# Rows of split keys and queries kept in HBM in the order of the stack that reads them

## The chip, the cores and the metric

One Trainium2 chip, eight NeuronCores. The batch of 32 is cut into eight parts, and every core runs the same program on four elements of it with no exchange between cores. The time is that of the device, in microseconds, from the slowest core; times named here are medians of several executions, and the profile shows one execution. In a core TensorE (PE) multiplies, VectorE (DVE), ScalarE (ACT) and GpSimd (POOL) do the rest, and SyncE (SP) issues every DMA of this kernel, in one queue.

## The reference

A cross attention and a feed-forward layer, both with a residual sum. Layer norms are without weights.

```python
# x (32, 100, 256), ctx (32, 361, 256), 16 heads of 16, mask all zeros in these inputs
q = layernorm(x)
scores = einsum('bhqd,bhkd->bhqk', heads(q), heads(ctx)) + mask
att = einsum('bhqk,bhkd->bhqd', softmax(scores), heads(ctx))
x = x + relu(merge(att) @ wo_w.T + wo_b)
# FFN: every operand is quantized in blocks of 16 to a grid of eight values and their signs
g = fp4(layernorm(x)) @ fp4(w_gate).T          # (.., 704)
u = fp4(layernorm(x)) @ fp4(w_up).T
x = x + fp4(silu(g) * u) @ fp4(w_down).T
```

Scores have no scale factor and so are large: products of one fp16 rounding would not be exact enough, and the kernel splits queries and keys into a high and a low part in fp16.

## The kernel before

**Work.** A core works on four batch elements, here "batch 0" to "batch 3". Keys arrive transposed: feature on the partitions (two halves of 128), 361 keys along the row. ScalarE rounds them to fp16 (`high_keys`, k_hi), GpSimd takes what is left (`low_keys`, k_lo). Queries are normalized, turned by PE, and split by ScalarE (`high_queries`, q_hi) and VectorE (`low_queries`, q_lo), with a mask that leaves one of the two heads of each group of 32 features. Buffers of the parts alternate between two, so batch 2 writes where batch 0 was, once batch 0 has been spilled.

**Stacks.** A pair of heads needs 32 features. To get hi*hi + hi*lo + lo*hi from one product of 96 rows, the parts are stacked on the partitions: keys as hi, lo, hi; queries as hi, hi, lo. Partition row 96 holds ones (keys) and the negated row maximum (queries), so the scores product subtracts the maximum. Since a stack moves data between partitions, it goes over HBM: a *spill* writes a part from SBUF to the tensors key_rows or query_rows (L246), and *stack* DMAs read it back into partitions 0-31, 32-63 and 64-95 of key_stack or query_stack (L249). There are three slots of stacks; batch 3 takes batch 0's once its scores are done (`slot_free`).

In the kernel before, each part of a batch has its own HBM tensor of [128, 2 halves, n], written as it lies. A stack DMA reads it as 32 partitions by 8 pieces of n values: 722 B a piece for keys, 400 B for queries. Three such DMAs fill the keys of a batch and three the queries.

**Order.** All DMAs stand in SyncE's program in a written order (L292 to L346), each with the wait that its data needs: a wait holds up everything behind it. Loads of x, mask, the three weights and keys come first; spills and stacks of batches 0, 1, 2 follow, with the keys of batch 3, the values and the maxima's row (`stack_max`, L282) between them.

PE's order is also written out (from L1240). `max_scores(b, h)` (L1199, for batch 0 L1204 from the unstacked high parts) makes the raw scores of a head, of which VectorE takes the maximum (L759). After sixteen, `turn_max` turns the maxima and VectorE puts them in fp16 (L764), which `stack_max` copies into row 96. `scores(b, n)` (L1230) then makes the scores transposed, ScalarE takes exponentials (L546), and `attend` (L1128) multiplies with the values (val_ones). Batch 0's maxima don't need stacks; batch 1's wait for batch 1's stacks, and batch 0's scores for batch 0's stacks and for row 96. Between them PE turns the quantized weights (L1076). From about 75 us on the feed-forward part joins in: VectorE, GpSimd and PE quantize, turn and multiply (L1136, `gate_up` and `down`).

Of the kernel before, what the change touches and what calls it, by code (L numbers as in the profile page):

```python
# [14 lines left out]
F16 = mybir.dt.float16  # L15
# [7 lines left out]
L = 361  # L23
# [19 lines left out]
DOWN_TILES = [(part * PART + n, rows) for part in range(PARTS) for n, rows in PART_TILES]  # L43
PAIRS = H // 2


# [22 lines left out]
def xattn_ffn(nc, x, keys_t, values, mask, wo_t_in, w_gate, w_up, w_down, key_rows, query_rows, out):  # L69
    stack = ExitStack()  # L70
    with stack:
# [22 lines left out]
        key_t = [sb(f"key_t{b}", [P, HALVES, L]) for b in range(B)]  # L94
        k_hi = [sb(f"k_hi{i}", [P, HALVES, L], F16) for i in range(2)]
        k_lo = [sb(f"k_lo{i}", [P, HALVES, L], F16) for i in range(2)]
        key_stack = sb("key_stack", [SPLIT_ROWS + 1, STACKS, PAIRS, L], F16)
# [5 lines left out]
        q_norm = sb("q_norm", [S, B, D])  # L103
        q_hi = [sb(f"q_hi{i}", [P, HALVES, 2, S], F16) for i in range(2)]
        q_lo = [sb(f"q_lo{i}", [P, HALVES, 2, S], F16) for i in range(2)]
        query_stack = sb("query_stack", [SPLIT_ROWS + 1, STACKS, PAIRS, 2, S], F16)
# [111 lines left out]

        STACKED = 16 * 3

# [3 lines left out]
        def _(sp):  # L224
# [19 lines left out]

            def spill(src, dst, done):
                sp.dma_start(dst, src).then_inc(done, 16)  # L246

            def stack(src, dst, r, done):
                sp.dma_start(dst[PAIR * r:PAIR * (r + 1)].rearrange("p (k j) n -> p k j n", k=HALVES),  # L249
                             src.rearrange("(j p) k n -> p k j n", j=JS)).then_inc(done, 16)  # L250

            def flat_heads(ap):
                return ap.rearrange("p a c q -> p a (c q)")

            def slot_free(b):
# [4 lines left out]
            def spill_keys(b, part):  # L260
                sp.wait_ge(s[("k_high", "k_low")[part]], b + 1)
                spill((k_hi, k_lo)[part][b % 2][:, :, :], key_rows[b][part], k_spilled[b][part])

            def stack_keys(b, part):
                slot_free(b)
                sp.wait_ge(k_spilled[b][part], 16)
                for r in ((0, 2), (1,))[part]:
                    stack(key_rows[b][part], key_stack[:, b % STACKS], r, k_stacked[b])

            def spill_queries(b, part):  # L270
                sp.wait_ge(s[("q_high", "q_low")[part]], 2 * b + 2)
                spill(flat_heads((q_hi, q_lo)[part][b % 2][:, :, :, :]), query_rows[b][part], q_spilled[b][part])

            def stack_queries(b, part):
                slot_free(b)
                sp.wait_ge(q_spilled[b][part], 16)
                for r in ((0, 1), (2,))[part]:
                    stack(query_rows[b][part], flat_heads(query_stack[:, b % STACKS]), r, q_stacked[b])

# [55 lines left out]
            spill_keys(3, 1)  # L335
            stack_queries(3, 1)
            stack_queries(3, 0)
            stack_keys(3, 1)
            stack_keys(3, 0)
            stack_max(2)  # L340
# [385 lines left out]
        def _(dve):  # L726
# [28 lines left out]
            def read_max(b, h):  # L755
                if h == 0 and b >= 2:
                    dve.wait_ge(s["nm_turned"], b - 1)
                dve.wait_ge(s["max_ready"], H * b + h + 1)
                nc.vector.tensor_reduce(neg_max[b % 2][:, h:h + 1], psum[0:S, MAXB + (H * b + h) % MAX_BANKS, 0:L], AX.X, ALU.max,  # L759
                                        negate=True).then_inc(s["max_read"], 1)  # L760
# [267 lines left out]
        def _(pe):  # L1028
# [153 lines left out]
            def attend_and_feed(masked):  # L1182
                def max_scores(b, h):

                    a, c = divmod(h, 2)
                    if h == 0:
                        if b:
                            pe.wait_ge(k_stacked[b], STACKED)  # L1190
                            pe.wait_ge(q_stacked[b], STACKED)
                        else:
                            pe.wait_ge(s["k_high"], 1)
                            pe.wait_ge(s["q_high"], 2)
                    if H * b + h >= MAX_BANKS:
                        pe.wait_ge(s["max_read"], H * b + h - MAX_BANKS + 1)
                    dst = psum[0:S, MAXB + (H * b + h) % MAX_BANKS, 0:L]
                    if b:
                        last = nc.tensor.matmul(dst, query_stack[0:SPLIT_ROWS, b % STACKS, a, c, :], key_stack[0:SPLIT_ROWS, b % STACKS, a, :],  # L1199
                                                start=True, stop=not masked)  # L1200
                    else:
                        half, j = divmod(a, JS)
                        rows = slice(PAIR * j, PAIR * (j + 1))
                        last = nc.tensor.matmul(dst, q_hi[0][rows, half, c, :], k_hi[0][rows, half, :], start=True, stop=not masked)  # L1204
                    if masked:
                        last = nc.tensor.matmul(dst, ident[0:S, 0:S], mask_t[:, b, :], start=False, stop=True)
                    last.then_inc(s["max_ready"], 1)

                def scores(b, n):
# [17 lines left out]
                    for half in range(HALVES):  # L1227
                        a = half * JS + j
                        dst = psum[0:rows, SCORE + n % 2, half * 2 * S:(half + 1) * 2 * S]
                        last = nc.tensor.matmul(dst, key_stack[0:used, b % STACKS, a, n0:n0 + rows],  # L1230
                                                query_stack[0:used, b % STACKS, a, :, :].rearrange("p c q -> p (c q)"),
                                                start=(half == 0), stop=not masked, skip_group_check=True)
                        for c in range(2 if masked else 0):
                            one = dst[:, c * S:(c + 1) * S]
                            nc.tensor.matmul(one, mask_t[:, b, n0:n0 + rows], ident[0:S, 0:S], start=False, stop=False, skip_group_check=True)
                            last = nc.tensor.matmul(one, ident[0:H, 2 * a + c:2 * a + c + 1].broadcast_to([H, rows]), neg_max_t[b][:, :],
                                                    start=False, stop=True, skip_group_check=True)
# [238 lines left out]
```

## Time and profile before

| | |
|---|---|
| time, median of 3 runs | 144.89 us (143.26 to 145.29) |
| profiled execution, span of the slowest core (core 2) | 142.0 us; its time outside the span is not given |
| spans of the eight cores | 134.7 to 142.0 us |
| busy, share of the span | PE 72%, VectorE 67%, ScalarE 51%, GpSimd 50% |
| DMA | 13.35 MB in 11,999 packets; 37.2% of 16 engines' span |
| chain that ended last | PE 33%, DMA 24%, VectorE 16% |
| in that chain by line | key_stack<-key_rows 10%, key_t loads 7%, query_rows<-q_lo 4%, key_rows<-k_lo 4% |

How to read it: busy shares are averages over stages with different limits, so they don't say what a change in one stage is worth. The chain follows the last instruction back to what released each step; a DMA in it is a transfer on which everything later depended. A row of one engine in order of time gives the start, the duration, the line and, in brackets, how long the engine stood idle before it and what ended that. A DMA's issue on SyncE is the start of its way; its landing comes later and is given as time from issue.

### The profile page before, as it was taken

The numbers are of one execution on the slowest core, as the hardware profiler recorded it, in microseconds if no ns is written. First come the engines' busy times: TensorE is split into PE (matmuls) and PEld (weight loads), VectorE is DVE, ScalarE is ACT, GpSimd is POOL, SyncE is SP. The second block draws the span as 40 slices with busy tenths as digits, with TensorE's granted clock in tenths as the row PEclk, the third lists the DMA queues.
The fourth block names the chain that finished last, engine by engine and source line by source line (L and its number), as shares of the span: only waits on it lengthen the run. The fifth ranks groups of instructions, "written<-read, shape, count | busy, mean of one in ns | idle before, by whom it ended". The sixth has DMA issues, their size and how long they took to land.

```text
span 142.0 us, 2766 instructions; the slowest of 8 cores (134.7 to 142.0 us)
## 1 busy us (share of the span) xinstructions
PE 102.6 (72%) x1021; PEld 77.7 (55%) x1021; DVE 95.5 (67%) x208; ACT 73.0 (51%) x145; POOL 70.8 (50%) x85
## 2 busy tenths in 40 slices
PE   0002367500797279999999799999998997798992
PEld 0001122100354248778777377677997887797781
DVE  2516689950697016573649998818899989999921
ACT  3046349294085034554434889795683456644310
POOL 3032972993049980009408301200977868999500
PEclk9999999999999999999999999999999999999999
DMA  2999687889268992348103000000000000000110
GB/s 67 260 317 332 206 245 175 185 188 197 78 153 126 192 239 85 136 125 162 24 0 123 0 5 0 1 5 0 5 2 5 0 0 5 0 5 7 30 49 29
DMA packets 11999, 13.35 MB, mean 94 GB/s; under 512 B 4104, under 2 KB 10448, under 8 KB 11984
## 3 DMA queue, kind: packets, MB, share of 16 engines
q1 hardware_dynamic: 11984, 13.14, 37.2%
q8 instruction: 10, 0.16, 0.5%
q14 instruction: 5, 0.04, 0.1%
HBM read 10.40 MB, written 2.71 MB: 92 GB/s over the span
## 4 chain that ended last, share of the span: by engine, by line
PE 33%; DMA 24%; DVE 16%; issue 8%; SPq 6%; POOL 5%; ACT 5%; ACTq 0%; POOLq 0%
DMA key_stack<-key_rows 10%; DMA key_t<-in_keys_t 7%; PE psum L1136 6%; PE psum L1230 5%; PE psum L1128 5%; PE psum L1199 5%; DMA query_rows<-q_lo 4%; DMA key_rows<-k_lo 4%; PE psum L1076 3%; DVE w_raw L808 3%; PE psum L1105 3%; DVE w_g L814 3%; SPq L249 2%; PE psum L1084 2%; DVE neg_max L759 2%
## 5 line engine op out<-in xcount | busy, mean ns | idle before, releaser
L759 DVE TENSOR_REDUCE neg_max<-psum 100x1 f32<-100x361 f32 x64 | 30.5, 521 | 19.6 <-PE psum L1199 18.0
L546 ACT ACTIVATE probs<-psum 128x400 f32<-128x400 f32 (+1 forms) x48 | 22.7, 505 | 17.5 <-PE psum L1230 17.1
L1199 PE MATMUL psum<-key_stack,query_stack 96*100 96x361 f16 x48 | 19.6, 457 | 10.5 <-DMA key_stack<-key_rows 9.7
L1230 PE MATMUL psum<-query_stack,key_stack 97*128 97x200 f16 (+1 forms) x96 | 18.1, 301 | 0.9 <-ACT probs L546 0.4
L418 POOL TENSOR_TENSOR w_part_hi<-w_g,w_top 128x1536 fp32r<-128x1536 f32 (+1 forms) x3 | 8.2, 2738 | 18.6 <-DVE w_g L802 18.6
L1199 PEld LDWEIGHTS psum<-key_stack,query_stack 96*100 96x100 f16 x48 | 7.5, 166 | 15.0 <-DMA key_stack<-key_rows 10.4
L1128 PE MATMUL psum<-probs,val_ones 128*17 128x100 f32 (+1 forms) x384 | 12.5, 280 | 3.5 <-issue 3.5
L1230 PEld LDWEIGHTS psum<-query_stack,key_stack 97*128 97x128 f16 (+1 forms) x96 | 10.7, 130 | 6.2 <-issue 2.1
L1128 PEld LDWEIGHTS psum<-probs,val_ones 128*17 128x17 f32 (+1 forms) x384 | 9.3, 108 | 5.4 <-issue 4.4
L1204 PE MATMUL psum<-k_hi,q_hi 32*100 32x361 f16 x16 | 7.1, 527 | 6.3 <-issue 4.5
L1136 PE MATMUL psum<-wgu_hi,x_hi 128*100 128x352 f32 x32 | 10.9, 340 | 0.0
L1136 PE MATMUL psum<-wgu_lo,x_hi 128*100 128x352 f32 x32 | 10.3, 323 | 0.0
L1136 PE MATMUL psum<-wgu_hi,x_lo 128*100 128x352 f32 x32 | 10.3, 323 | 0.0
L385 POOL TENSOR_TENSOR w_raw<-w_raw,w_inv 128x1536 f32<-128x1536 f32 (+1 forms) x3 | 8.2, 2733 | 2.2 <-DVE w_inv L788 2.2
L426 POOL TENSOR_TENSOR x_ratio<-x_val,x_inv 100x256 f32<-100x256 f32 x4 | 2.5, 624 | 12.2 <-DVE x_inv L834 12.2
L1105 PE MATMUL psum<-wo_t,att_raw 128*100 128x256 f32 x32 | 8.2, 402 | 0.0
L418 POOL TENSOR_TENSOR w_part_lo<-w_g,w_scale 128x1536 fp32r<-128x1536 f32 (+1 forms) x3 | 8.2, 2739 | 0.0
L568 ACT CAST wgu_hi<-psum 128x512 fp32r<-128x512 f32 (+1 forms) x8 | 3.6, 455 | 8.9 <-PE psum L1076 8.7
L1048 PE MATMUL psum<-ident,mask_sum 100*1 100x100 f32 x1 | 0.3, 324 | 10.8 <-ACT w_g L597 10.8
L1204 PEld LDWEIGHTS psum<-k_hi,q_hi 32*100 32x100 f16 x16 | 2.3, 162 | 10.3 <-DVE neg_max L759 5.3
L435 POOL TENSOR_TENSOR w_g<-w_g,h_scale 100x352 f32<-100x352 f32 x8 | 6.5, 814 | 2.7 <-DVE w_g L814 2.7
L1076 PE MATMUL psum<-ident_r,w_part_lo 128*128 128x128 f32 (+2 forms) x36 | 6.8, 295 | 1.3 <-ACT wd_lo L568 0.8
(106 smaller groups left out, 263.2 us busy)
## 6 DMA issues: line engine op xcount, KB each, us to landing
key_stack<-key_rows SPq DMA_DIRECT2D x12, 180.5 KB, 5.1
val_ones<-in_values SPq DMA_DIRECT2D x4, 408.0 KB, 5.7
key_t<-in_keys_t SPq DMA_DIRECT2D x4, 361.0 KB, 9.5
query_stack<-query_rows SPq DMA_DIRECT2D x12, 100.0 KB, 4.0
w_raw<-in_w_gate SPq DMA_DIRECT2D x1, 768.0 KB, 9.6
w_raw<-in_w_up SPq DMA_DIRECT2D x1, 768.0 KB, 11.3
key_rows<-k_hi SPq DMA_DIRECT2D x4, 180.5 KB, 5.2
key_rows<-k_lo SPq DMA_DIRECT2D x4, 180.5 KB, 5.8
```

The lines of the kernel that those rows point to most:

```text
L385: nc.gpsimd.tensor_tensor(by_block(w_raw[i][:, :]), by_block(w_raw[i][:, :]), per_block(w_inv[i][:, :], P, w_n[i]), ALU.mult).then_inc(s[" ...
L418: nc.gpsimd.tensor_tensor(by_block(w_part[k][:, 0:w_n[i]]), by_block(w_g[i][:, :]), per_block((w_top, w_low)[k][i][:, :], P, w_n[i]), ALU. ...
L435: nc.gpsimd.tensor_tensor(by_block(deq[k][i][:, :]), by_block(grid[k][i][:, :]), per_block(scale[k][i][:, :], S, widths[k]), ALU.mult).the ...
L546: nc.scalar.activation(probs[kt][0:rows, j, :, :].rearrange("p g q -> p (g q)"), psum[0:rows, SCORE + n % 2, 0:GS * S], ACT.Exp).then_inc( ...
L759: nc.vector.tensor_reduce(neg_max[b % 2][:, h:h + 1], psum[0:S, MAXB + (H * b + h) % MAX_BANKS, 0:L], AX.X, ALU.max, negate=True).then_inc ...
L1076: last = nc.tensor.transpose(turn_bank(rows, BANK).bitcast(F32R)[:, col:col + cols], src, ident_r[0:cols, 0:cols])
L1105: last = nc.tensor.matmul(proj_bank, att[b][:, g, :], wo_t[:, g, :], start=(g == 0), stop=(g == GS - 1))
L1128: last = nc.tensor.matmul(att_bank[PAIR * j:PAIR * j + VW, g * S:(g + 1) * S], val_ones[b][0:rows, kt, h * VW:(h + 1) * VW], probs[kt][0:r ...
L1136: product = nc.tensor.matmul(dst, lhs(l, k), rhs(r, k), start=(first and i == 0), stop=(last and i == len(terms) - 1))
L1199: last = nc.tensor.matmul(dst, query_stack[0:SPLIT_ROWS, b % STACKS, a, c, :], key_stack[0:SPLIT_ROWS, b % STACKS, a, :], start=True, stop ...
L1204: last = nc.tensor.matmul(dst, q_hi[0][rows, half, c, :], k_hi[0][rows, half, :], start=True, stop=not masked)
L1230: last = nc.tensor.matmul(dst, key_stack[0:used, b % STACKS, a, n0:n0 + rows], query_stack[0:used, b % STACKS, a, :, :].rearrange("p c q - ...
```

## The change

The HBM tensors of a batch's high and low part become one, laid out (part, 32 features, 4, 2 halves and n values), which is the order in which a stack holds them. A spill has the same 128 pieces as before (1,444 B for keys, 800 B for queries), but each goes to its place in that order. The read-back then takes whole rows of a stack (5,776 B for keys, 3,200 B for queries): one DMA of 64 partitions from both parts, one of 32 partitions from the high part. The DMA of 64 waits for both spills of its batch. Within a stack the pairs of heads now stand in another order, which PLACE gives; PE and VectorE address their operands and columns through it. High and low part become two halves of one SBUF tile. In SyncE's program the stacks of batch 0 move behind those of batch 1 and behind the load of batch 3's keys, the values of batch 0 move ahead of batch 2's spills and of `stack_max(0)`, and the DMAs of batches 2 and 3 change places among themselves.

```diff
+PLACE = [j * HALVES + half for half in range(HALVES) for j in range(JS)]
...
-        STACKED = 16 * 3
+        STACKED = 16 * 2
...
             def spill_keys(b, part):
                 sp.wait_ge(s[("k_high", "k_low")[part]], b + 1)
-                spill((k_hi, k_lo)[part][b % 2][:, :, :], key_rows[b][part], k_spilled[b][part])
+                sp.dma_start(key_rows[b][part].rearrange("p j n -> j p n"),
+                             k_parts[b % 2][:, part].rearrange("p k n -> p (k n)")).then_inc(k_spilled[b][part], 16)
             def stack_keys(b, part):
                 slot_free(b)
-                sp.wait_ge(k_spilled[b][part], 16)
-                for r in ((0, 2), (1,))[part]:
-                    stack(key_rows[b][part], key_stack[:, b % STACKS], r, k_stacked[b])
+                for h in (0, 1) if part == 0 else (0,):
+                    sp.wait_ge(k_spilled[b][h], 16)
+                rows, parts = ((0, 2 * PAIR), (0, 2)) if part == 0 else ((2 * PAIR, SPLIT_ROWS), (0, 1))
+                sp.dma_start(key_stack[rows[0]:rows[1], b % STACKS].rearrange("p a n -> p (a n)"),
+                             key_rows[b][parts[0]:parts[1]].rearrange("h p j n -> (h p) (j n)")).then_inc(k_stacked[b], 16)
...  (spill_queries and stack_queries alike; there part 0 is the DMA of 32 rows, part 1 that of rows 32 to 95)
             spill_keys(0, 1)
-            stack_keys(0, 0)
             spill_queries(0, 0)
             spill_queries(1, 1)
             spill_keys(1, 1)
             stack_queries(1, 0)
+            stack_keys(1, 1)
+            stack_queries(1, 1)
             stack_keys(1, 0)
-            stack_queries(1, 1)
             load_keys(3)
-            stack_keys(1, 1)
             stack_queries(0, 0)
             stack_queries(0, 1)
+            stack_keys(0, 1)
+            stack_keys(0, 0)
+            load_values(0)
             spill_queries(2, 0)
-            stack_keys(0, 1)
             spill_keys(2, 0)
             stack_max(0)
             spill_queries(2, 1)
+            spill_keys(2, 1)
             stack_queries(2, 0)
-            spill_keys(2, 1)
-            load_values(0)
+            stack_keys(2, 1)
+            stack_queries(2, 1)
             stack_keys(2, 0)
-            stack_queries(2, 1)
-            stack_keys(2, 1)
...
+                at = 2 * PLACE[h // 2] + h % 2
+                nc.vector.tensor_reduce(neg_max[b % 2][:, at:at + 1], ...)
...
+    key_rows, query_rows = ([nc.dram_tensor(f"{k}_rows{b}", (2, PAIR, JS, HALVES * n), F16, kind="Internal").ap() for b in range(B)]
```

## Rows read from the trace of the kernel before

**Rows 1.** The cores: span, mean granted clock; die 0 is cores 0 to 3.
```profile
core 2: 142.0 us, clock 1.000
...
core 7: 134.7 us, clock 0.973
...
die 0 (median of its cores): 140.4 us, clock 0.982
```

**Rows 2.** The chain of waits that ended last: start us, duration us, what.
```profile
29.55 6.45 DMA key_stack<-key_rows
...
45.60 7.36 DMA key_stack<-key_rows
```

**Rows 3.** TensorE in order of time: start, duration, what; in brackets idle before, releaser.
```profile
36.04 0.84 PE L1199 MATMUL psum<-key_stack,query_stack 96*100 96x361 f16 x2 [8.65 <-DMA key_stack<-key_rows]
...
39.18 0.82 PE L1230 MATMUL psum<-query_stack,key_stack 97*128 97x200 f16 x4 [0.36 <-DMA query_stack<-neg_max_t]
...
44.42 0.81 PE L1199 MATMUL psum<-key_stack,query_stack 96*100 96x361 f16 x2
...
48.77 1.54 PE L1128 MATMUL psum<-probs,val_ones 128*17 128x100 f32 x32 [3.54 <-issue]
...
53.01 0.54 PE L1199 MATMUL psum<-key_stack,query_stack 96*100 96x361 f16 x1 [1.02 <-DMA key_stack<-key_rows]
...
74.71 0.36 PE L1199 MATMUL psum<-key_stack,query_stack 96*100 96x361 f16 x1
```

**Rows 4.** SyncE's DMA issues in order of time: start us, duration us, what.
```profile
20.18 1.72 SPq L249 DMA_DIRECT2D key_stack<-key_rows  x2
...
37.37 0.56 SPq L282 DMA_DIRECT2D query_stack<-neg_max_t  x1
...
40.53 0.43 SPq L229 DMA_DIRECT2D val_ones<-in_values  x1
...
63.55 1.88 SPq L249 DMA_DIRECT2D key_stack<-key_rows  x3
```

**Rows 5.** Single DMA issues (duration ns, start us) and time to landing, us.
```profile
L232 SPq DMA_DIRECT2D w_raw<-in_w_down x1: 432/432/432, 15.6 to 15.6; - x1
...
DMA to landing us min/median/max: 6.0/6.0/6.0
...
L229 SPq DMA_DIRECT2D val_ones<-in_values x1: 432/432/432, 40.5 to 40.5; - x1
...
DMA to landing us min/median/max: 8.1/8.1/8.1
...
L246 SPq DMA_DIRECT2D key_rows<-k_lo x1: 446/446/446, 59.7 to 59.7; - x1
...
DMA to landing us min/median/max: 2.3/2.3/2.3
```

**Rows 6.** Core 2 by stretch: engines' busy us, granted clock, DMA share, GB/s.
```profile
3.10:3.90 0.80, 0.00 (x0) 0.00 (x0) 0.00 (x0) 0.00 (x0) 0.00 (x0) 1.00 0.67 237
9.00:10.00 1.00, 0.00 (x0) 0.00 (x0) 0.10 (x1) 0.81 (x1) 0.00 (x0) 1.00 1.01 388
59.65:60.05 0.40, 0.40 (x3) 0.09 (x2) 0.03 (x1) 0.00 (x0) 0.00 (x0) 1.00 0.78 254
60.62:61.20 0.58, 0.58 (x4) 0.41 (x3) 0.36 (x1) 0.06 (x1) 0.00 (x0) 1.00 0.91 314
62.10:65.00 2.90, 2.90 (x40) 2.06 (x38) 1.89 (x2) 1.91 (x4) 1.39 (x1) 1.00 0.52 107
65.20:68.00 2.80, 2.80 (x17) 2.21 (x15) 1.08 (x3) 1.24 (x4) 2.80 (x2) 1.00 0.97 189
```

**Rows 7.** VectorE in order of time, columns as in rows 3.
```profile
29.79 0.52 DVE L759 TENSOR_REDUCE neg_max<-psum 100x1 f32<-100x361 f32 x1
```

**Rows 8.** Core 1, then core 7, from 60 to 70 us, columns as in rows 6.
```profile
60.00:70.00 10.00, 10.00 (x100) 7.76 (x99) 5.85 (x11) 5.02 (x11) 5.57 (x2) 0.50 0.46 88
...
60.00:70.00 10.00, 8.87 (x162) 6.58 (x151) 8.49 (x18) 5.33 (x14) 7.31 (x5) 1.00 0.49 116
```

More of the change, by code:

```diff
@@ L94, in xattn_ffn @@
         key_t = [sb(f"key_t{b}", [P, HALVES, L]) for b in range(B)]
-        k_hi = [sb(f"k_hi{i}", [P, HALVES, L], F16) for i in range(2)]
-        k_lo = [sb(f"k_lo{i}", [P, HALVES, L], F16) for i in range(2)]
+        k_parts = [sb(f"k_parts{i}", [P, 2, HALVES, L], F16) for i in range(2)]
+        k_hi, k_lo = ([t[:, part] for t in k_parts] for part in range(2))
         key_stack = sb("key_stack", [SPLIT_ROWS + 1, STACKS, PAIRS, L], F16)
@@ L103, in xattn_ffn @@
         q_norm = sb("q_norm", [S, B, D])
-        q_hi = [sb(f"q_hi{i}", [P, HALVES, 2, S], F16) for i in range(2)]
-        q_lo = [sb(f"q_lo{i}", [P, HALVES, 2, S], F16) for i in range(2)]
+        q_parts = [sb(f"q_parts{i}", [P, 2, HALVES, 2, S], F16) for i in range(2)]
+        q_hi, q_lo = ([t[:, part] for t in q_parts] for part in range(2))
         query_stack = sb("query_stack", [SPLIT_ROWS + 1, STACKS, PAIRS, 2, S], F16)
@@ L241, in load_projection @@
                 sp.dma_start(wo_t[:, :, :], wo_t_in).then_inc(wo_loaded, 16)
[L245 to L253, printed above, removed]
             def slot_free(b):
@@ L1198, in max_scores @@
                     if b:
-                        last = nc.tensor.matmul(dst, query_stack[0:SPLIT_ROWS, b % STACKS, a, c, :], key_stack[0:SPLIT_ROWS, b % STACKS, a, :],
+                        last = nc.tensor.matmul(dst, query_stack[0:SPLIT_ROWS, b % STACKS, PLACE[a], c, :], key_stack[0:SPLIT_ROWS, b % STACKS, PLACE[a], :],
                                                 start=True, stop=not masked)
@@ L1229, in scores @@
                         dst = psum[0:rows, SCORE + n % 2, half * 2 * S:(half + 1) * 2 * S]
-                        last = nc.tensor.matmul(dst, key_stack[0:used, b % STACKS, a, n0:n0 + rows],
-                                                query_stack[0:used, b % STACKS, a, :, :].rearrange("p c q -> p (c q)"),
+                        last = nc.tensor.matmul(dst, key_stack[0:used, b % STACKS, PLACE[a], n0:n0 + rows],
+                                                query_stack[0:used, b % STACKS, PLACE[a], :, :].rearrange("p c q -> p (c q)"),
                                                 start=(half == 0), stop=not masked, skip_group_check=True)
@@ L1235, in scores @@
                             nc.tensor.matmul(one, mask_t[:, b, n0:n0 + rows], ident[0:S, 0:S], start=False, stop=False, skip_group_check=True)
-                            last = nc.tensor.matmul(one, ident[0:H, 2 * a + c:2 * a + c + 1].broadcast_to([H, rows]), neg_max_t[b][:, :],
+                            last = nc.tensor.matmul(one, ident[0:H, 2 * PLACE[a] + c:2 * PLACE[a] + c + 1].broadcast_to([H, rows]), neg_max_t[b][:, :],
                                                     start=False, stop=True, skip_group_check=True)
@@ L1469 @@
     out = nc.dram_tensor("out", (B, S, D), F32, kind="ExternalOutput").ap()
-    key_rows, query_rows = ([[nc.dram_tensor(f"{k}_rows{b}_{part}", (P, HALVES, n), F16, kind="Internal").ap() for part in range(2)] for b in range(B)]
+    key_rows, query_rows = ([nc.dram_tensor(f"{k}_rows{b}", (2, PAIR, JS, HALVES * n), F16, kind="Internal").ap() for b in range(B)]
                             for k, n in (("key", L), ("query", 2 * S)))
```

15 lines of the change are left out of this document (9 added, 6 removed).

## Prediction

> **What bounds the kernel now.** I read the cores' spans first, then the chain of waits, then PE in order of time, then SyncE's issues, and last single transfers. The profiled execution's slowest core spans 142.0 us [rows 1]; nothing else of that execution's time is given, and the median of the runs, 144.89, lies 2.9 us above the span. I add 2.9 to every span below.
>
> The chain of waits passes through the rows' way over HBM: a read-back of keys that takes 6.45 us and one that takes 7.36 [rows 2]. In order of time PE shows what this costs. Batch 0's maxima are done at 27.4; batch 1's first product runs at 36.04, after 8.65 us of idleness that a key read-back ends. The scores of batch 0 begin at 39.18, on the landing of the maxima's row. Then PE runs to 45.23 (the row at 44.42 lasts 0.81) and stands until 48.77, and at 53.01 it has lost 1.02 to batch 2's keys [rows 3]. The gap of 3.54 has no releaser by name, but the next instruction needs the values of batch 0, issued at 40.53 and landed 8.1 later, at 48.6 [rows 4, 5]. So the loss has three places, 8.65, 3.54 and 1.02, all set by one DMA queue. From 53 on PE is closely packed and no transfer ends a wait of length; I carry a shift at 53 one for one to the end.
>
> **The read-backs.** Each batch's keys and queries come back in 2 + 2 DMAs for 3 + 3, with the same bytes. That takes two issues of 0.6 to 0.9 us off SyncE per batch [rows 4], which only matters where SyncE isn't waiting anyhow. A piece grows from 722 B (keys) or 400 B (queries) to a whole row, 5,776 or 3,200 B. What does that buy? Queries' three read-backs ran at 107 GB/s with the engines half idle, the keys' at 189 GB/s with the engines at 0.97; a load with long rows on all 128 partitions reached 388 [rows 6]. Queries thus have room for speed; keys go into 32 or 64 partitions before and after, and 189 is the nearest row to them. I take 388 for queries (307 KB: 0.8 us for 2.9) and a value between both for keys where they queue behind others (554 KB: 2.2, between 1.4 and 2.9).
>
> **The spills are where I part from the plain reading.** They keep their bytes and their 128 pieces, but the destination now counts j first, and j has 4 values; before, both sides counted 128 rows first. How a transfer is shared among the 16 DMA engines can be seen at the start of the trace: the load of x counts 100 rows first and keeps the engines at 0.67 while it flows alone; the weights' load counts 128 and keeps them at 1.01 [rows 6]. 100 cannot be cut into 16 equal shares but into 10, and 10/16 is 0.63. A count of 4 can feed 4 engines. So I take it that a spill now runs on four engines.
> The Trainium skill says so outright (DMA: Bandwidth & Descriptors, section on why a DMA increments its semaphore by 16): the number of engines is the largest up to 16 that divides the slowest count of both sides. By it the spills get 4, and without it 16; the row of x agrees with it (10).
>
> Price: alone in the queue, a query spill's packets took 0.40 us at a share of 0.78 and a key spill's 0.58 at 0.91 [rows 6]. On four engines that is 0.40 x 0.78 x 4 = 1.25 and 0.58 x 0.91 x 4 = 2.11 us. Bounds: x's rate of 237/10 = 23.7 GB/s per engine gives 1.08 and 1.95; the windows without the share give 1.60 and 2.32.
>
> **Batch 1's rows.** Six spills stand in the queue behind the down weights, with no read-back between them any more: three of queries, three of keys, 10.1 us on the four engines (9.1 to 11.8). The down weights land at 15.6 + 6.0 = 21.6 [rows 5]. A quiet key spill lands 2.3 after issue [rows 5], 0.94 before its first packet, 0.58 of data, so 0.8 after the last; the engines are free at 20.8. The two spills ahead of the weights put 3.4 - 1.0 = 2.4 more on the four, so 20.8 to 23.2; I take 21.4, as the other twelve are done with the weights first and leave the memory to the four. k_lo of batch 1 has left at 31.5 and landed at 32.3. stack_keys(1, 0) now needs both halves and stands last: 0.94 + 370 KB at 189 GB/s (1.96) + 0.8 = 3.7, so 36.0. That is just when it comes now: **the first stall stays**, 0 us, between -2.6 and +3.5. While SyncE waits for these spills, only batch 1's other read-backs and the loads behind them stand behind it. ScalarE's high_queries(2) waits for q_hi of batch 0, fourth among the six (21.4 + 1.25 + 2.11 + 2.11 + 1.25 + 0.8 = 28.9), and VectorE's last maximum of batch 0, at 29.79 [rows 7], comes two steps behind it; a slip of even 3 us would be hidden behind the 36.0.
>
> **The maxima's row.** stack_max(0) is issued 1.4 after batch 1's rows, as now, at 37.4. Now its queue is nearly empty; after the change it has ahead of it, on the four engines and from 35.2 on: keys of batch 3 (370 KB at 388 GB/s, 0.95), batch 0's queries 0.8 and keys 2.2, values 0 (418 KB, 1.1), and two spills of batch 2 (3.4): 8.5 us, landing at 43.7 + 0.8 = 44.5. With 388 and the cheap spills throughout it is 7.3, with 189 and the dear ones 10.4. Now the row lands at 39.1 [rows 3]: **+5.4**. Until then PE has only six products of batch 1 to do.
>
> **What is given back.** Values 0 have long landed when PE comes to them: **-3.5**. Batch 2's last spills leave at 43.7 + 3.4 = 47.1, land at 47.9 and are read back by 51.6; PE comes to them at 44.5 + 6.1 + 3.2 = 53.8, so the third stall goes: **-1.0**. Batch 3's rows have time to spare: the last keys are issued by 65.4 [rows 4], and PE asks for them at 74.71 [rows 3]. The new column order (PLACE) moves offsets only; instructions, counts and shapes on PE and VectorE are the same: 0.
>
> Sum: 0 + 5.4 - 3.5 - 1.0 = **+0.9**, span 142.9, time 144.89 + 0.9 = **145.8**. With the ends of the first stall and of the queue together it is -2.9 to +6.3; they won't all fall on one side, so this case's own range is 142 to 149.5.
>
> **The rivals.**
> *Sixteen engines after all* (the lowering may put the 32 or the 128 first; x's share speaks against it, if only for loads). The six spills take 3 x 0.40 + 3 x 0.58 = 2.9, k_lo(1) lands near 24.6 and its read-back, with the two others of batch 1 in front, near 29.5. VectorE is busy with batch 0 until 30.3 [rows 7], so batch 1 begins 6 us earlier. The maxima's row then goes out at 31.6 and has 0.95 + 0.8 + 2.9 + 1.1 + 1.0 = 6.8 us in the queue from 28.6: it lands at 36.2, -2.9. With -3.5 - 1.0 this is -7.4: **137.5**, between 135 and 140.
> *The maxima's row waits longer still* (slower). PE cannot begin batch 0's scores without it, and the values, two spills and all of batch 0's rows now go before it. If each read-back runs at 189 GB/s at best (queries 1.6, keys 2.9) and the spills take 3.9, the queue is 10.4 and the row lands at 46.4; with the first stall 1 us longer as well, 47.4, +8.3 - 4.5 = +3.8: **148.7**. It decides once the row lands after 46.5. For it: the keys' 189 at a share of 0.97; against it: the four engines run their share of a read-back late and alone.
> On this the Trainium skill (SBUF — State Buffer, section on the DMA port swizzle) says that partitions 0 to 63 reach no more ports than 0 to 31, about 196 GB/s for either; the keys' 189 agrees, and by it a 64-row read-back gains nothing from its length.
> *PE's clock rises sooner.* Core 7 ended at 134.7 us [rows 1] and had the clock granted at 1.00 from 60 to 70, where core 1 had 0.50, the lower level of 1.2 GHz, with PE busy throughout [rows 8]. Two stalls fewer make PE denser from 44 on. But a die's median is 140.4 [rows 1], and the slowest core counts: worth some 6 us if all gain, **139**.
>
> **How the numbers follow.** Chances: forecast 0.58, sixteen engines 0.18, longer wait 0.19, clock 0.05. Predicted time 145.8; range 139 to 149.5: it leaves out most of the sixteen-engine case and the far end of the longer wait. Under 2% (2.9 us) this kernel's measurement can hardly tell a difference. Faster: 0.17 + 0.04 + 0.04 of the forecast's lower end = 0.25. Slower: 0.14 of the longer wait and 0.06 of the forecast = 0.20. Same: 0.55.
>
> **What will show it.** Spills with the DMA engines near a quarter busy and a quiet key spill landing after 3.5 us or more (2.3 now) show the four engines; with 2.5 or less that step is wrong, and so is the forecast. PE's first product of batch 1 near 36, the first scores near 44.5, no gap before the values, none at batch 2. If the maxima's row lands by 41, the queue was over-priced; if batch 1 starts before 33, the spills were.

## The result and the profile after

| | before | changed |
|---|---|---|
| time, median of all | 145.16 us (5 runs, 143.26 to 149.36) | 150.81 us (5 runs, 148.99 to 151.57) |
| ratio | | 1.037, interval 1.019 to 1.055 |
| profiled execution, span of core 2, the slowest of both | 142.0 us | 146.9 us (its time: 148.99, the shortest of the five) |
| DMA packets | 11,999 | 6,303 for the same 13.35 MB |

The changed kernel is slower by 3.7%, by this ratio some 5.3 us; the forecast was +0.9 and 145.8, its range ended at 149.5. The ratio leaves out executions that ran longer with a die at a lower clock, and so does every time and difference of the experiments that isn't marked "all"; a number in brackets counts the executions that stay. In the changed kernel the spills stand at L253 (keys) and L266 (queries), the read-backs at L261 and L274, the maxima's row at L279; PE's lines are two lower than before.

I read the spans first: core 2 is 4.9 us longer than in [rows 1], the median of its die 1.6.

```profile
core 2: 146.9 us, clock 0.940
core 3: 139.8 us, clock 1.000
...
die 0 (median of its cores): 142.0 us, clock 0.988
```

Then the chain of waits (start, duration, what). In [rows 2] two read-backs stood there. Now two spills of 10.60 us from issue to landing stand ahead of the read-backs, a SyncE issue of 2.49 us ahead of the first, and one maxima's row behind all.

```profile
21.78 2.49 SPq L266
24.31 10.60 DMA key_rows<-k_parts
34.97 4.49 DMA key_stack<-key_rows
...
42.14 10.60 DMA key_rows<-k_parts
52.80 4.37 DMA key_stack<-key_rows
...
58.39 4.98 DMA query_stack<-neg_max_t
```

How the spills flow is best seen in the view of the DMA engines from 15 to 40 us in 40 slices (busy share in tenths, then GB/s): from 21.2 to 28.1 us only spills and the rest of the weights on their engines are under way, and the share is 2 tenths at 84 to 108 GB/s.

```profile
DMA  5125989433222222222226962222275300599999
GB/s 205 55 45 148 218 232 328 150 97 117 107 108 100 86 84 88 90 88 88 90 90 140 261 189 82 82 96 74 87 124 190 121 21 0 120 286 236 213 320 331
```

In the semaphore records four engines report the end of each of these spills and ten that of x's load. By the last of them, the spills ahead of batch 1's first product ended at 25.37, 27.47, 29.63, 30.82, 32.08 and 34.91: about 2.1 us for keys and 1.2 for queries, but 2.8 for the last, which parts of read-backs ran beside. The same records show what the maxima's row waited for: twelve engines had reported it by 45.80, and the other four from 49.09 to 49.36, each 0.2 us behind an engine's report of the key spill ahead of it (48.90 to 49.17).

PE in order of time, columns as in [rows 3]:

```profile
39.50 0.84 PE L1197 MATMUL psum<-key_stack,query_stack 96*100 96x361 f16 x2 [11.75 <-DMA key_stack<-key_rows]
...
49.49 0.82 PE L1228 MATMUL psum<-query_stack,key_stack 97*128 97x200 f16 x4 [7.22 <-DMA query_stack<-neg_max_t]
...
54.72 0.88 PE L1126 MATMUL psum<-probs,val_ones 128*17 128x100 f32 x32
...
57.21 0.36 PE L1197 MATMUL psum<-key_stack,query_stack 96*100 96x361 f16 x1 [0.58 <-DMA key_stack<-key_rows]
...
63.42 0.52 PE L1228 MATMUL psum<-query_stack,key_stack 97*128 97x200 f16 x4 [1.48 <-DMA query_stack<-neg_max_t]
...
79.76 0.35 PE L1228 MATMUL psum<-query_stack,key_stack 97*128 97x200 f16 x2 [0.68 <-DMA query_stack<-neg_max_t]
```

Against [rows 3]: batch 1's first product +3.5, batch 0's first scores +10.3, batch 2's first product +4.2. The gap ahead of the values is gone. Two waits for maxima's rows are new on this core; five others wait instead for batch 3's keys, 2.3 to 3.1 us, as core 7 does here:

```profile
75.69 0.36 PE L1197 MATMUL psum<-key_stack,query_stack 96*100 96x361 f16 x1 [3.06 <-DMA key_stack<-key_rows]
```

Last the granted clock by stretch: core 2, then core 3, columns as in [rows 6]. Over 64 to 75 us core 2 is at about the lower of the two levels (1.2 of 2.4 GHz) and busy throughout; core 3 is at the upper one, gets 147 matmuls done where core 2 does 102, and stands part of the time. Core 2 falls back once more from 85 to 92. From its first product of batch 2 to the end core 2 takes 89.7 us, core 3 (from 58.0) 81.8. Set product against product, core 2 falls 4.6 us behind core 3 from 64.4 to 76.2, gets 2.3 of them back as core 3 waits for batch 3's keys, loses 2.0 up to 84.3 and another 2.9 up to 93.2; from there the distance stays. So the two stretches at the lower level account for most of the 7.1 us between them.

```profile
64.00:75.00 11.00, 11.00 (x102) 8.35 (x102) 4.66 (x10) 4.83 (x11) 5.57 (x2) 0.53 0.41 108
...
85.00:92.00 7.00, 7.00 (x54) 5.15 (x55) 4.64 (x11) 6.05 (x9) 0.62 (x1) 0.52 0.01 2
...
64.00:75.00 11.00, 8.74 (x147) 6.93 (x147) 8.65 (x17) 5.35 (x13) 8.04 (x5) 1.00 0.59 151
```

### The profile page after: what moved, and what is told of

It is laid out like the page before. It is cut to its first block, busy times and chain, and to the rows that moved or that the text cites. A ratio compares the mean times of both kernels' runs of the same rounds, so it can differ in the third digit from the quotient of the medians.

```text
span 146.9 us, 2764 instructions; the slowest of 8 cores (139.8 to 146.9 us)
## 1 busy us (share of the span) xinstructions
PE 99.6 (68%) x1021; PEld 76.0 (52%) x1021; DVE 95.6 (65%) x208; ACT 73.2 (50%) x145; POOL 70.8 (48%) x85
## 2 busy tenths in 40 slices
DMA packets 6303, 13.35 MB, mean 91 GB/s; under 512 B 712, under 2 KB 3984, under 8 KB 6288
## 4 chain that ended last, share of the span: by engine, by line
PE 31%; DMA 30%; DVE 18%; issue 7%; SPq 6%; POOL 5%; ACT 2%; POOLq 0%; ACTq 0%; DVEq 0%
DMA key_rows<-k_parts 14%; DMA key_t<-in_keys_t 7%; DMA key_stack<-key_rows 6%; PE psum L1134 6%; PE psum L1228 5%; PE psum L1103 5%; PE psum L1197 4%; PE psum L1126 4%; DMA query_stack<-neg_max_t 3%; DVE w_raw L806 3%; SPq L266 3%; DVE neg_max L757 3%; DVE w_g L812 3%; PE psum L1093 3%; PE psum L1082 2%
## 5 line engine op out<-in xcount | busy, mean ns | idle before, releaser
L543 ACT ACTIVATE probs<-psum 128x400 f32<-128x400 f32 (+1 forms) x48 | 22.8, 505 | 26.3 <-PE psum L1228 25.9
L1197 PE MATMUL psum<-key_stack,query_stack 96*100 96x361 f16 x48 | 18.4, 433 | 12.5 <-DMA key_stack<-key_rows 12.3
L1228 PE MATMUL psum<-query_stack,key_stack 97*128 97x200 f16 (+1 forms) x96 | 17.4, 293 | 9.6 <-DMA query_stack<-neg_max_t 9.4
L1228 PEld LDWEIGHTS psum<-query_stack,key_stack 97*128 97x128 f16 (+1 forms) x96 | 9.8, 124 | 15.0 <-issue 8.6
L1197 PEld LDWEIGHTS psum<-key_stack,query_stack 96*100 96x100 f16 x48 | 7.3, 162 | 16.2 <-DMA key_stack<-key_rows 12.9
L1202 PE MATMUL psum<-k_parts,q_parts 32*100 32x361 f16 x16 | 7.1, 526 | 6.2 <-issue 4.5
L1126 PE MATMUL psum<-probs,val_ones 128*17 128x100 f32 (+1 forms) x384 | 11.0, 257 | 0.0
L1134 PE MATMUL psum<-wgu_hi,x_lo 128*100 128x352 f32 x32 | 10.3, 323 | 0.0
L1134 PE MATMUL psum<-wgu_lo,x_hi 128*100 128x352 f32 x32 | 10.3, 323 | 0.0
L1103 PE MATMUL psum<-wo_t,att_raw 128*100 128x256 f32 x32 | 9.2, 441 | 0.0
L1126 PEld LDWEIGHTS psum<-probs,val_ones 128*17 128x17 f32 (+1 forms) x384 | 8.1, 99 | 1.5 <-issue 0.6
L1202 PEld LDWEIGHTS psum<-k_parts,q_parts 32*100 32x100 f16 x16 | 2.2, 161 | 10.3 <-DVE neg_max L757 5.3
L1103 PEld LDWEIGHTS psum<-wo_t,att_raw 128*100 128x100 f32 x32 | 6.6, 207 | 1.9
L1134 PE MATMUL psum<-wd_hi,w_part_hi 128*100 128x256 f32 (+1 forms) x24 | 7.0, 294 | 0.7 <-DVE q_norm L856 0.7
```

The costliest lines, as they stand in the source:

```text
L543: nc.scalar.activation(probs[kt][0:rows, j, :, :].rearrange("p g q -> p (g q)"), psum[0:rows, SCORE + n % 2, 0:GS * S], ACT.Exp).then_inc( ...
L1103: last = nc.tensor.matmul(proj_bank, att[b][:, g, :], wo_t[:, g, :], start=(g == 0), stop=(g == GS - 1))
L1126: last = nc.tensor.matmul(att_bank[PAIR * j:PAIR * j + VW, g * S:(g + 1) * S], val_ones[b][0:rows, kt, h * VW:(h + 1) * VW], probs[kt][0:r ...
L1134: product = nc.tensor.matmul(dst, lhs(l, k), rhs(r, k), start=(first and i == 0), stop=(last and i == len(terms) - 1))
L1228: last = nc.tensor.matmul(dst, key_stack[0:used, b % STACKS, PLACE[a], n0:n0 + rows], query_stack[0:used, b % STACKS, PLACE[a], :, :].rear ...
```

## The experiments

Each is compared with the kernel before on the same chip. "Batch 1", "scores" and "batch 2" are PE's first instruction of each on the slowest core of the profiled execution.

| kernel | engines of a spill | us (executions) | before beside it | difference | batch 1 | scores | batch 2 |
|---|---|---|---|---|---|---|---|
| before | 16 | 144.6, by the ratio | | | 36.0 | 39.2 | 53.0 |
| changed | 4 | 149.94 (2) | 144.6, by the ratio | +5.3 | 39.5 | 49.5 | 57.2 |
| e1_flat_spill | 16 | 137.23 (4) | 143.82 (3) | -6.6 | 33.4 | 42.0 | 49.9 |
| e2_before_four | 4 | 149.12 (1) | 143.82 (3) | +5.3 | 42.5 | 48.0 | 56.8 |
| e3_order_only | 16 | 137.66 (2) | 143.82 (3) | -6.2 | 34.0 | 43.6 | 51.1 |
| e6_pieces_doubled | 16 | 137.72 (3) | 143.82 (3) | -6.1 | 34.3 | 43.3 | 51.0 |
| e4_max_first | 4 | 151.95 (all 6) | 145.81 (all 7) | +6.1 | 39.2 | 44.0 | 58.5 |
| e5_old_order | 4 | 149.95 (1) | 143.83 (2) | +6.1 | 41.2 | 46.4 | 55.8 |
| e8_weights_later | 4 | 147.32 (1) | 143.83 (2) | +3.5 | 38.7 | 49.3 | 57.4 |
| e9_doubled_max_first | 16 | 140.63 (2) | 143.83 (2) | -3.2 | 32.6 | 39.2 | 50.0 |
| e10_spill_in_four | 4 x 16 | 143.28 (1) | 144.10 (3) | -0.8 | 40.4 | 48.4 | 55.6 |
| e11_doubled_old_order | 16 | 141.50 (3) | 144.10 (3) | -2.6 | 35.5 | 38.8 | 49.2 |

Times are medians. e2, e5, e8 and e10 rest on one execution each, so a difference of one or two us between them tells nothing; e4 has none, and its six stand for it.

**e1_flat_spill: the same change, sixteen engines.** Only the destination's count is another; order, waits, read-backs and bytes are the change's. The 128 pieces then lie one behind another in HBM, so the stacks hold features in the wrong rows.

```diff
-                sp.dma_start(key_rows[b][part].rearrange("p j n -> j p n"),
+                sp.dma_start(key_rows[b][part].rearrange("p j n -> (p j) n"),
...
-                sp.dma_start(query_rows[b][part].rearrange("p j n -> j p n"),
+                sp.dma_start(query_rows[b][part].rearrange("p j n -> (p j) n"),
```

> The changed kernel with one thing altered: a spill writes its 128 pieces one after the other (destination counted 128 first), so that it may run on 16 engines again; bytes, pieces, read-backs and order are those of the change. The features then stand in the wrong rows of the stacks, so the products mean nothing; the time is what is asked. Theory A (spills on four engines are what makes the change slower): a spill's packets are through in 0.4 us (queries) and 0.6 us (keys) instead of 1.25 and 2.06; batch 1's first product comes at 31 to 33 us instead of 39.5, the first scores at 37 to 40 instead of 49.5, time 138 to 142. Theory B (the new order does it: values, batch 0's rows and two spills go ahead of the maxima's row): the first scores still come after 45, time 146 or more. Theory C (read-backs of 64 rows are slow): batch 1's last key read-back still takes over 4 us and time stays above 144.

Measured: 137.23 us, ratio 0.958 (0.947 to 0.970) to the kernel before. Sixteen engines report each spill. PE in order of time, as above:

```profile
33.40 0.84 PE L1197 MATMUL psum<-key_stack,query_stack 96*100 96x361 f16 x2 [5.86 <-DMA key_stack<-key_rows]
...
42.02 0.82 PE L1228 MATMUL psum<-query_stack,key_stack 97*128 97x200 f16 x4 [5.85 <-DMA query_stack<-neg_max_t]
```

No wait for the values or for batch 2 is left. One word in the destination is worth some 12 us: differences of -6.6 and +5.3. On the profiled cores 7.4 us of it are there by batch 2's first product; the rest comes later, where core 2 of the changed kernel falls back to the lower clock twice and e1's core 4 once (69.2 to 79.4). So neither the order nor the 64-row read-backs slow the change down; the spills do. Scores at 42.0 are later than theory A had them, and the time is still below its range. The word changes two things at once, the number of engines and the places of the pieces; e2 and e10 tell them apart.

**e2_before_four: the old kernel, four engines.** A gap of one row in the HBM tensor keeps the counts 4 and 32 apart; order and read-backs are the old ones.

```diff
-(f"{k}_rows{b}_{part}", (P, HALVES, n), F16, kind="Internal").ap()
+(f"{k}_rows{b}_{part}", (JS, PAIR + 1, HALVES, n), F16, kind="Internal").ap()[:, 0:PAIR]
...
-                sp.dma_start(dst, src).then_inc(done, 16)
+                sp.dma_start(dst.rearrange("j p k n -> j p (k n)"), src.rearrange("p k n -> p (k n)")).then_inc(done, 16)
```

> The kernel before with a gap in its HBM tensors after every 32 rows, so that a spill's destination counts 4 first and runs on four engines; everything else is as before, order and three read-backs in pieces too. Theory A: spills cost 1.25 and 2.06 us each in the queue, batch 1's first product moves from 36.0 to 39 to 42 us, time 148 to 153. Theory B: spills don't matter much, time within 1.5 us of the kernel before. Theory C: the same as B.

Measured: 149.12 us (1; all five 149.12 to 154.62), +5.3. PE again:

```profile
42.47 0.84 PE L1199 MATMUL psum<-key_stack,query_stack 96*100 96x361 f16 x2 [14.78 <-DMA key_stack<-key_rows]
47.97 0.82 PE L1230 MATMUL psum<-query_stack,key_stack 97*128 97x200 f16 x4 [2.72 <-DMA query_stack<-neg_max_t]
```

Four engines report each spill, and the first stall grows from 8.65 to 14.78. The slow-down comes without anything else of the change, and here the pieces lie in HBM as before, but for the gaps: the cause is shown from both sides.

**e3_order_only and e6_pieces_doubled: what the other parts are worth.** The first puts the old DMAs, unchanged, into the changed order. The second keeps the changed order and PLACE too, but writes the parts into HBM as they lie and reads them back in three DMAs with pieces twice as long as before (1,444 and 800 B).

```diff
-            stack_keys(0, 0)
...
-            load_keys(3)
...
+            load_keys(3)
...
+            stack_keys(0, 0)
+            load_values(0)
+            spill_queries(2, 0)
```

> The kernel before, its spills and its three read-backs in pieces unchanged, with its DMAs in the order of the change (the key read-backs of the high part stand where the change has those of 32 rows, those of the low part where it has those of 64). Theory A: the order is good by itself; values come early, the gap of 3.5 us and that of batch 2 go, batch 1 begins at 31 to 34 us; time 138 to 142. Theory B: the maxima's row lands after 44 and the time is 146 or more. Theory C says nothing of it.

```diff
-                sp.dma_start(key_rows[b][part].rearrange("p j n -> j p n"),
+                sp.dma_start(key_rows[b][part].rearrange("j p n -> (j p) n"),
...
+                for r in ((0, 2), (1,))[part]:
+                    sp.dma_start(key_stack[PAIR * r:PAIR * (r + 1), b % STACKS].rearrange("p (j k) n -> p j (k n)", j=JS),
+                                 key_rows[b][part].rearrange("j p n -> p j n")).then_inc(k_stacked[b], 16)
```

> The change's order of the heads in a stack and of the DMAs, but HBM tensors as they were: contiguous spills counted 128 first, and three read-backs whose pieces are twice as long as before (1,444 and 800 B, 128 instead of 256 pieces in a DMA). Theory A: as fast as the flat spill, 137 to 142, batch 1 begins at 31 to 33. Theory B: 146 or more. Theory C (length of rows matters little, since the ports limit them): within 1 us of the flat spill's time; if long rows are what helps, 2 us or more behind it.

Measured: 137.66 (2; all four 137.56 to 144.35) and 137.72 us (3), the latter at a ratio of 0.963 (0.951 to 0.974). The order alone gives -6.2. In this order neither pieces of twice the length (-6.1) nor whole rows (e1, -6.6) add anything that these runs tell from nothing. e3_order_only and e6_pieces_doubled beat both kernels.

**e4_max_first and e5_old_order: is it what the maxima's row waits behind?** e4 puts that row ahead of the values and of batch 2's spills; e5 runs the changed DMAs in the old order.

```diff
+            stack_max(0)
             load_values(0)
             spill_queries(2, 0)
             spill_keys(2, 0)
-            stack_max(0)
```

> The changed kernel with stack_max(0) ahead of the values of batch 0 and of batch 2's first two spills; spills still on four engines. Theory D (under four engines it is the sum of all spills in the queue that sets when PE can go on, whatever stands first): batch 0's scores begin at 44 to 45 instead of 49.5, but batch 2's spills leave 2 us later and PE stands at batch 2's first maximum, which comes at 57 to 60 as in the changed kernel; time 148 to 152. Theory B (what the change lost it lost by putting values and spills ahead of the maxima's row): time falls by the 5 us that the scores come earlier, 144 to 147.

```diff
-            stack_keys(0, 1)
-            stack_keys(0, 0)
-            load_values(0)
             spill_queries(2, 0)
+            stack_keys(0, 0)
...
+            load_values(0)
```

> The changed kernel's tensors, its spills on four engines and its two read-backs with whole rows, in the order of the kernel before (of the two key read-backs the one of 32 rows stands where the high part stood, the one of 64 where the low part stood). Theory D: the order is worth little as long as spills take 1.25 and 2.06 us each; read-backs between them make batch 1 later, at 40 to 42, the maxima's row earlier, at 46 to 48, time 149 to 153. Theory B: without the new order most of the loss is gone, 144 to 147.

Measured: 151.95 (all six, 149.5 to 153.16) and 149.95 us (1; all six 147.78 to 150.21). PE of e4:

```profile
44.02 0.82 PE L1228 MATMUL psum<-query_stack,key_stack 97*128 97x200 f16 x4 [2.05 <-DMA query_stack<-neg_max_t]
...
58.46 0.54 PE L1197 MATMUL psum<-key_stack,query_stack 96*100 96x361 f16 x1 [6.62 <-DMA key_stack<-key_rows]
```

Scores begin 5.5 us earlier than in the changed kernel, and all of it stands again ahead of batch 2, whose first product comes 1.3 later. With four engines the changed order lies at +5.3 and the old one at +6.1, and no execution of the three orders came below 147.78: none helps. In e4 the delay moves from one wait to the next.

**e8_weights_later: do the down weights make the first stall?** They move behind the six spills.

```diff
-            load_weight(2)
...
             spill_keys(1, 1)
+            load_weight(2)
```

> The changed kernel with the load of the down weights behind the six spills instead of ahead of four of them. It asks why the first stall came out 3.5 us longer than my sum. Theory E (the four engines reached the spills only when they were through with two spills and the weights, at 22.8 instead of the 21.4 that I took): batch 1's first product comes at 36 to 37 instead of 39.5, the scores at 46 to 47, time 2 to 3 us less. Theory F (the spills themselves, or the read-back behind them, are slower than I took): batch 1 stays within 1 us of 39.5.

Measured: 147.32 us (1; all four 147.32 to 150.65), +3.5 against the change's +5.3. The first of the six spills ended 2.8 earlier than in the changed kernel (22.60 for 25.37), the last only 1.2 (33.71 for 34.91): key spills then took 2.8 to 3.2 us each. Batch 1 began at 37.2 to 39.2 over the cores, for 38.6 to 40.7. So the weights' place explains about 1.5 us of a first stall that grew by 3.5, less than theory E had, and the spills' slower flow takes back part of it. Whether the time gained is due to it stays open: two chips, and ranges that overlap.

**e9_doubled_max_first: is the wait for the maxima's row a loss?** e6_pieces_doubled with that row sent early, as in e4; the edit is e4's.

> The kernel with doubled pieces and spills on sixteen engines (the change's order), with stack_max(0) ahead of the values and of batch 2's first two spills. There the scores began at 43.3 with 6.3 us of waiting for the maxima's row. Theory G (that wait is a loss): scores begin at 38 to 40, values and batch 2's rows stay in time, time 3 to 4 us less, 133 to 135. Theory H (the wait costs little, because the work that piles up behind it lets PE run dense and its clock rise at once): the scores come earlier but the clock later, time within 1.5 us of 137.6.

Measured: 140.63 us (2; all four 139.88 to 143.46), -3.2 where e6 had -6.1 on its chip: slower than either theory had it. PE, and then the stretches of core 1, columns as before:

```profile
39.22 0.82 PE L1226 MATMUL psum<-query_stack,key_stack 97*128 97x200 f16 x4 [3.86 <-DMA query_stack<-neg_max_t]
...
50.01 0.54 PE L1195 MATMUL psum<-key_stack,query_stack 96*100 96x361 f16 x1 [3.09 <-DMA key_stack<-key_rows]
```

```profile
45.30:48.70 3.40, 1.62 (x35) 1.09 (x25) 0.83 (x2) 1.35 (x4) 3.32 (x4) 1.00 0.99 237
48.70:50.00 1.30, 0.00 (x0) 0.00 (x0) 0.00 (x0) 0.00 (x0) 0.60 (x2) 0.51 0.92 309
50.00:69.00 19.00, 18.99 (x166) 14.78 (x167) 11.39 (x22) 9.04 (x21) 5.57 (x2) 0.50 0.41 116
```

In e6 scores begin at 43.30, four us later, and PE is busy without a gap up to 64 us, with the clock granted in full from its first recorded rise at 49.6 on:

```profile
44.00:50.00 6.00, 6.00 (x56) 4.13 (x54) 4.36 (x9) 4.69 (x11) 5.96 (x4) 1.00 0.88 205
50.00:64.00 14.00, 14.00 (x211) 11.16 (x207) 11.66 (x25) 10.30 (x26) 6.47 (x4) 1.00 0.57 168
```

Here the earlier start is lost in a wait for batch 2 (3.09). The clock rose to the upper level at 45.3, with PE idle for half of the stretch that followed, and fell at 48.7; PE then worked for some 19 us at the lower level. So the early row isn't worth having here: first a wait further on takes it, then the clock takes more. On the other cores the lower level lasted at first for 7 to 17 us, too. e6 and e9 ran on two chips, so how much the early row costs isn't firm.

**e10_spill_in_four: four DMAs of 32 partitions each.** The same HBM layout, sixteen engines, and four issues for one.

```diff
+                for j in range(JS):
+                    sp.dma_start(key_rows[b][part][:, j],
+                                 k_parts[b % 2][PAIR * j:PAIR * (j + 1), part].rearrange("p k n -> p (k n)")).then_inc(k_spilled[b][part], 16)
```

> The changed kernel with every spill issued as four DMAs of 32 partitions, so that each counts 32 first and can use sixteen engines; layout, read-backs with whole rows and order are the change's, and the output stays what it must be. If the four engines are the fault, this mends it but for SyncE's time: eighteen more issues of 0.35 to 0.6 us ahead of batch 1's read-backs are 6 to 10 us, of which some 4 lie in time when SyncE waits. Batch 1's first product at 34 to 37, time 138 to 143; over 147 if something other than the number of engines makes spills in this layout slow (their scattered places in HBM).

Measured: 143.28 us in the one execution that counts, beside 144.10; the median of all four is 148.67 (143.28 to 150.3). So whether this way out gives the loss back stays open. The trace shows where its own delay lies. SyncE's issues in order of time:

```profile
23.07 3.67 SPq L255 DMA_DIRECT2D key_rows<-k_parts  x8
26.79 3.73 SPq L269 DMA_DIRECT2D query_rows<-q_parts  x8
30.56 1.81 SPq L255 DMA_DIRECT2D key_rows<-k_parts  x4
```

Sixteen issues for two key spills and two query spills take 7.4 us, and the last part of batch 1's last spill has left only at 32.4. It ends at 33.60, 1.3 us before the same spill on four engines, but batch 1's first read-backs, which the changed kernel issued at 25.9 and 27.9, go out behind it at 32.4 and 32.9, and batch 1 begins at 40.4. A new bound takes the place of the old one: SyncE's issues at 0.42 to 0.47 us each, one behind another. The scattered places in HBM aren't what is slow: the four parts of one key spill report between 25.60 and 26.62, within 1.0 us, where a whole one took 2.1 on four engines.

**e11_doubled_old_order: the longer pieces alone.** e6_pieces_doubled with the old order.

```diff
-            stack_keys(0, 0)
-            stack_keys(0, 1)
-            load_values(0)
             spill_queries(2, 0)
+            stack_keys(0, 1)
...
+            load_values(0)
```

> Contiguous spills on sixteen engines and three read-backs with pieces twice as long, in the order of the kernel before. It shows what longer pieces are worth without the new order. If the order is what gains (five us of order alone were measured), this stays within 2 us of the kernel before, 142 to 146; if the longer pieces gain by themselves, 138 to 141, with batch 1 starting by 33.

Measured: 141.50 us, ratio 0.980 (0.966 to 0.994). Longer pieces are worth some 2.6 us in the old order; in the new one (e3 and e6) the runs show nothing of them. Beside e5, the same order on four engines with whole rows, at +6.1, it prices the four engines at 8.7 us (e2, with the old pieces, at 5.3); in the new order they cost 12, because the gain of that order goes with them.

## Why the prediction was wrong

The spans of core 2 give the sum by the prediction's own steps:

| step | forecast | measured |
|---|---|---|
| Batch 1's rows: its first product | 0 | +3.5 |
| The maxima's row, on top of that (first scores +10.3 in all) | +5.4 | +6.8 |
| What is given back, up to batch 2's first product | -4.5 | -6.1 |
| from there to the end | 0 | +0.7 |
| sum | +0.9 | +4.9 |

**Where I parted from the plain reading: the mechanism held.** A spill runs on four engines, at about a quarter of the DMA engines, and the prices of 1.25 and 2.11 us were measured as 1.2 and 2.1, but for the last of the six, 2.8. By the Trainium skill (DMA: Bandwidth & Descriptors, section on why a DMA increments its semaphore by 16) the slowest counts of both sides decide, which gives 4; the four reporting engines, and the 12 us between the changed kernel and e1, agree.

**The step "Batch 1's rows" failed**: 0 expected, +3.5 measured, the very end of its bounds (-2.6 to +3.5). The term that was mis-sized is the start of the queue, 21.4 chosen from 20.8 to 23.2. The down weights landed at 24.1 (16.2 + 7.9, for 21.6 before), so the first of the six spills ended at 25.37 in place of 23.5, 1.9 late, which puts the start of the queue at 23.3; four engines that carry 1/16 of the weights each as well as whole spills finish both late. Parts of batch 1's read-backs ran between the spills (the 6 to 9 tenths in the view of the DMA engines), 0.7 more; the last read-back took 4.49 for 3.7, 0.8 more. I had argued that the other twelve engines would be done and leave the memory to the four; eleven had reported the weights by 20.53, but a rate of 84 to 108 GB/s shows no gain from it.

**The step "The maxima's row" failed in size**: first scores came at +10.3 for +5.4. Of the 4.9 missing, 3.5 are batch 1's delay, handed on, since the row is issued 1.3 us after its first product (40.82). The queue takes the other 1.4: 8.5 us from issue to landing for 7.1, inside its bounds. In the landings of single issues:

```profile
L279 SPq DMA_DIRECT2D query_stack<-neg_max_t x1: 573/573/573, 40.8 to 40.8; - x1
...
DMA to landing us min/median/max: 8.5/8.5/8.5
```

**"What is given back" came out larger, for another reason, and then ran out.** The 3.5 ahead of the values is back in full, as forecast. The 1.0 at batch 2 is not: 0.58 remains, because its last key spill took 10.60 us from its issue at 42.14 and its read-back landed at 57.2, not 51.6. Some 2.1 more are left for PE itself: with its work piled up it ran closely packed from 49.5, the clock rose at 54.2 (32 products of the attend group took 0.88 us, for 1.54 in [rows 3]) and less time was needed for the same products; how the 2.1 divide between the two wasn't tested.

**"Batch 3's rows have time to spare" was wrong.** k_lo of batch 3 leaves at 62.4 behind two query spills and ends at 69.4 by its semaphore records, its read-back lands at 73.4, and five cores stand 2.3 to 3.1 us for it. On core 2 the maxima's row of batch 1 is late instead (1.48), behind batch 3's first key spill. Priced at nothing, these waits use up what the clock could have given: after each gap the work spreads, and core 2 fell back to the lower level twice. Which gap brings a fall isn't shown; cores 1 and 3 waited 2.5 and 2.3 us there and stayed at the upper level.

**The range was cut on a false ground.** I let the ends of the first stall and of the queue add to +6.3 and then wrote that they won't all fall on one side, which took the range to 149.5. They did: both hang on the same four engines. Terms with one cause move together; the sum of the ends, 151.2, would have held the time. The 2.9 added to each span was about 0.8 too much (148.99 stands beside a span of 146.9 here), but it cancels in the forecast, which adds its +0.9 to the median.

**The rivals.** "The maxima's row waits longer still" is nearest: it was to decide once the row lands after 46.5, and it landed at 49.4. Its price of 148.7 lacked most of the first stall, as the forecast did. "Sixteen engines after all" gave 137.5, and e1, which brings them back, 137.2, but that agreement is partly chance: batch 1 was to begin 6 us earlier and began 2.6 earlier, the row was to land at 36.2 and first scores came at 42.0. PE made up for it, from scores to batch 2 in 7.8 us for 13.8 before. "PE's clock rises sooner" came true in its first half, since all eight cores reached the upper level at 53 to 57 us, where seven of them, a short spell of core 1 apart, had reached it only after 60; the slowest core lost it again, and that core counts.

**The read-backs** matter less than I let them: in the new order pieces of 722 B, 1,444 B and whole rows gave 137.66, 137.72 and 137.23 us. By the Trainium skill (SBUF — State Buffer, section on the DMA port swizzle) 64 partitions reach no more ports than 32; that e1, with read-backs of 64 rows, and e6, with 32, lie 0.5 us apart agrees, though no run here measures such a read-back by itself.

## What to carry to other kernels

Before a DMA's destination is laid out for its reader, count the slowest dimension on both of its sides: here a leading 4 in place of 128 left a spill on four of sixteen engines, which cost more than the longer rows and the better order gained together, while e6 keeps 128 in front at the writer, leaves the gathering to the reader and gains 4%, and the new order with the old layout (e3) gains as much. When several terms of a forecast hang on one resource, add their ends on the same side. And price a late start by what PE does afterwards, not by the wait alone: a row 4 us earlier made e9 slower than e6, since the next rows weren't there and the clock fell.

## What the runs showed of the hardware that I had not expected

A SyncE issue doesn't always take half a microsecond. With spills on four engines and several of them pending, single issues held SyncE for up to 2.49 us (the chain above), and the next two for 1.57 and 1.89; in order of time on SyncE:

```profile
21.12 3.15 SPq L266 DMA_DIRECT2D query_rows<-q_parts  x2
24.31 1.57 SPq L253 DMA_DIRECT2D key_rows<-k_parts  x1
25.93 1.89 SPq L274 DMA_DIRECT2D query_stack<-query_rows  x1
```

In e1, with the same issues, none of the six spills held SyncE that long (the last took 1.28), while e4, with four engines, repeats it (2.62, 1.57 and 1.89). But e10, with sixteen, has one issue of 1.72, so few engines aren't the only thing that brings it. The blocked issue ended at 24.27, as the first engine reported the end of batch 1's first query spill; that pending pieces on a few engines hold up the issue is a guess from this, not tested.

The granted clock is a second thing to read with care. Until a core's first recorded change the view prints 1.00, whatever the level: core 2 has 1.00 in [rows 6] from 65 to 68 us, before its first recorded rise at 72.3, while the duration of the attend group in [rows 3], 1.54 us for 32 products against 0.88 here, is that of the lower level. The mean clock of a core in [rows 1] suffers from the same, so durations of one form are the safer sign.
